# GpSimd's gathers of a group also wait for VectorE's dots two groups behind, in a five-layer graph attention kernel

## The edit

Before it issues the gathers of group q, GpSimd now also waits until VectorE has finished the dots of group q - 2 (the wait for `s_dot` at q - 1 is met by q - 1 finished groups, the last of which is q - 2). The first two groups of a layer don't have the wait. The helper `hold` is a wait followed by an increment of a semaphore that nobody waits for. Nothing is computed in another way, and the number of gathers stays.

```diff
                     if not is_first(q, RING):
 
                         hold(pool, s_wm, l * QUADS + q - (RING - 1))
+                    if not is_first(q, 2):
+                        hold(pool, s_dot, l * QUADS + q - 1)
                     half = slot // BQ
                     if is_first(q):
                         pool.tensor_copy(idx_now[:], idx[:, 0:2 * BS].rearrange("p (a c) -> p a c", a=2))
```

## The program it belongs to

```python
def hgt_conv(x, src, dst, ntype, etype, Wk, Wq, Wv, Wa, pri, att, msg, skip):
    n = x.shape[0]
    k = typed_linear(x, ntype, Wk).reshape(n, H, HD)
    q = typed_linear(x, ntype, Wq).reshape(n, H, HD)
    v = typed_linear(x, ntype, Wv).reshape(n, H, HD)
    kw = typed_linear_heads(k[src], etype, att)
    a = jnp.sum(kw * q[dst], axis=-1) * pri[:, etype].T / np.float32(np.sqrt(HD))
    amax = jax.ops.segment_max(a, dst, num_segments=n)
    ...
    ae = jnp.exp(a - amax[dst])
    w = ae / jax.ops.segment_sum(ae, dst, num_segments=n)[dst]
    m = typed_linear_heads(v[src], etype, msg) * w[:, :, None]
    h = jax.ops.segment_sum(m, dst, num_segments=n).reshape(n, D)
    h = typed_linear(h, ntype, Wa)
    alpha = jax.nn.sigmoid(skip)[ntype][:, None]
    return h * alpha + x * (jnp.float32(1.0) - alpha)
...
for l in range(L):
    h = hgt_conv(h, ...)
x = _layernorm(x + h)
```

## The kernel as it stood

| | value |
|---|---|
| median of 3 runs | 6982.6 us |
| profiled execution, its own time | 6970.61 us |
| its span | 6968.8 us |
| GpSimd busy | 4250.4 us (61%) |
| VectorE busy | 4878.0 us (70%) |
| TensorE matmuls busy | 4703.0 us (67%) |
| ScalarE busy | 3982.5 us (57%) |
| mean granted TensorE clock | 0.821 of full speed |
| edge stage of the first layer, from its first gather | about 334 to 1386 us |

### Its profile

One profiled execution on the slowest core, in us unless ns is written; L12 is line 12 of the kernel. 1 busy time (PEld: TensorE's weight loads), 2 busy tenths in 40 slices (PEclk: granted clock), 3 DMA queues, 4 the chain that ended last, 5 costly groups with the idle time before them and its releaser, 6 DMA issues.

```text
span 6968.8 us, 149271 instructions
## 1 busy us (share of the span) xinstructions
PE 4703.0 (67%) x33354; PEld 3994.9 (57%) x33355; DVE 4878.0 (70%) x13854; ACT 3982.5 (57%) x10329; POOL 4250.4 (61%) x4670
## 2 busy tenths in 40 slices
PE   2966666677666666866666669566666686666663
PEld 1855565556556555665555548455555475655552
DVE  6567777764777777557777775677777646777776
ACT  0456666634666665346666644566666346666661
POOL 0177777723777775257777741677777227777761
PEclk8978878888887887978888879788888887788877
DMA  1533333325333333343333325433333153333331
GB/s 49 235 105 105 104 104 104 101 87 198 104 104 104 103 104 91 137 159 105 104 103 103 104 63 204 119 103 103 104 104 105 58 221 105 104 104 103 104 93 37
DMA packets 273896, 775.35 MB, mean 111 GB/s; under 512 B 88672, under 2 KB 105157, under 8 KB 272709
## 3 DMA queue, kind: packets, MB, share of 16 engines
q0 software_dynamic: 199680, 545.53, 27.3%
q1 hardware_dynamic: 73668, 224.51, 8.3%
HBM read 573.87 MB, written 195.88 MB: 110 GB/s over the span
## 4 chain that ended last, share of the span: by engine, by line
PE 27%; issue 19%; DVEq 18%; DVE 15%; POOL 14%; DMA 6%; ACT 1%; POOLq 1%; ACTq 0%; SPq 0%
POOL rows L455 14%; DVEq L1082 5%; DMA rows<-table,idx_now 5%; PE ps L557 5%; DVEq L1072 5%; PE ps L650 4%; PE ps L634 4%; PE ps L655 3%; PE ps L539 3%; DVE h L953 2%; PE ps L560 2%; DVEq L232 2%; PE ps L649 1%; DVE wmsg L1048 1%; PE ps L595 1%
## 5 line engine op out<-in xcount | busy, mean ns | idle before, releaser
L455 POOL DMA_INDIRECT rows<-table,idx_now x4160 | 4010.7, 964 | 1269.9 <-issue 1112.4
L710 ACT ACTIVATE prod<-iota_n,dloc 128x128 bf16<-128x128 f32 x6240 | 1983.4, 389 | 49.8 <-issue 22.8
L649 PE MATMUL ps<-zeros,identb 128*128 128x132 bf16 x2080 | 520.0, 250 | 1628.9 <-DVE wmsg L1048 1401.8
L634 PE MATMUL ps<-qn,ohT 128*128 x8320 | 1474.0, 332 | 78.9 <-issue 50.4
L634 PEld LDWEIGHTS ps<-qn,ohT 128*128 128x128 f32 x8320 | 1291.9, 236 | 160.1 <-issue 142.9
L649 PEld LDWEIGHTS ps<-zeros,identb 128*128 128x128 bf16 x2080 | 226.7, 109 | 1802.9 <-issue 1682.0
L715 ACT ACTIVATE ohf<-prod,ones 128x512 f32<-128x512 bf16 x1040 | 750.7, 722 | 810.4 <-PE ps L655 731.8
L650 PE MATMUL ps<-wmsg,ohf 128*128 128x132 f32 x4160 | 1133.9, 362 | 0.0
L1066 DVE TENSOR_TENSOR prod<-ps,rows 128x512 f32<-128x512 f32 x1040 | 716.0, 688 | 530.2 <-DMA rows<-table,idx_now 422.8
L1044 DVE TENSOR_TENSOR wmsg<-rows,weight 128x512 f32<-128x512 f32 x1040 | 721.6, 694 | 384.6 <-issue 348.3
L655 PE MATMUL ps<-wmsg,ohf 128*128 128x132 f32 x4160 | 982.4, 325 | 0.0
(11 more groups left out here) (165 smaller groups left out, 5354.7 us busy)
## 6 DMA issues: line engine op xcount, KB each, us to landing
table<-rows SPq DMA_DIRECT2D x245, 768.0 KB, 3.3
rows<-table,idx_now POOLq DMA_INDIRECT x4160
rows<-in_node_type SPq DMA_DIRECT2D x5, 3072.0 KB, 9.4
out<-h SPq DMA_DIRECT2D x1, 3072.0 KB
wk<-in_L_gnn_Wk SPq DMA_DIRECT2D x20, 48.0 KB
wq<-in_L_gnn_Wq SPq DMA_DIRECT2D x20, 48.0 KB
wv<-in_L_gnn_Wv SPq DMA_DIRECT2D x20, 48.0 KB
wa<-in_L_gnn_Wa SPq DMA_DIRECT2D x20, 48.0 KB, 2.1
```

What stands on the lines that cost most here:

```text
L455: pool.indirect_dma_start(out=rows[:, slot, j, :], out_offset=None, in_=table, in_offset=bass.IndirectOffsetOnAxis(ap=idx_now[:, half, c:c ...
L634: last = pe.matmul(ps[:, 2 + b, j * P:(j + 1) * P], ohT[:, b, j, :], qn[:, at(ts[j]), :].rearrange("p a c -> p (a c)"), start=True, stop=True)
L649: pe.matmul(bank[:, AW:2 * AW], identb[:], zeros[:], start=True, stop=True)
L710: act.activation(squares[:, turn % 2, j * P:(j + 1) * P], iota_n[:], ACT.Square, bias=dloc[:, at(4 * q + j)], scale=-1.0)
```

## Expected

The prediction took GpSimd's gathers to pace the edge stage, and added 202 us of largest lags and 26 us of waking over 130 blocks to 6982.6 us: about 7210 us, range 7130 to 7290.

## On the chip

The kernel now needs 3.6% more time.

The kernel with the change takes 7235.3 us (median of 8 runs, 7231.4 to 7242.4), the kernel before, timed beside it, 6983.5 us. The ratio is 1.0364, with a 95% interval of 1.0352 to 1.0375: 252 us slower.

The account below looks back on a forecast made before the run.

Parts of the forecast that it names:

- GpSimd sets the pace, and VectorE's lag costs nothing today.: Edge stage: 4160 gathers of 964 ns pace it without real waits; VectorE falls behind beside the softmax pieces, costing nothing.
- Within a block the largest lag counts, not the sum.: Edge-stage blocks: holds such as 0.9 and 2.3 us don't add; the largest counts, and GpSimd doesn't win it back.
- In the other half the pipeline catches up, so the loss comes again in each block.: Fast half of each block: dots end about 1.6 us before gathers would ask, so the loss repeats over 130 blocks.
- 1.55 us of lag: GpSimd's wait for late dots per block, averaged over 25 blocks (0 to 3.1 us); over 130 blocks, 202 us.
- 0.2 us for waking: GpSimd's cost of waking from the wait, per block, estimated from the 0.30 us between gathers; 26 us in all.
- 0.27 us: Edge stage: the idle time the prediction gave between GpSimd's gathers, beside 964 ns each, 1.27 us in all.

## Looking back

### Why the prediction was right, and which of its terms was off

**The main cause.** GpSimd paces the edge stage, one gather each 1.27 us on average without a real pause, and the change makes it stand still until dots are done that VectorE finishes late in the half of each block that has the softmax. GpSimd's idle time before gathers rose by 263.8 us and its gathers' busy time fell by 10.9 us, which makes 252.9 us; the kernel became 252 us slower, 6983.5 to 7235.3 us. With the same wait moved back by one group, from two groups behind to three, the kernel took 6978.6 us, as before the change. So it is neither the wait as an instruction nor the dependence on VectorE as such, but that two groups are too few.

**"GpSimd sets the pace, and VectorE's lag costs nothing today."** Right. With two more scans in each block's softmax, about 1.0 us, the kernel without the wait took 7009.0 us, 29 us more, and GpSimd's idle time stayed at 1270.0 us; its gathers took 24.7 us longer, which is another effect (last section). With the wait the same work cost 138 us (7235.3 to 7373.4 us), and in the traces GpSimd's idle time grew by 122.0 us and its gathers' busy time by 19.1 us. The change turned VectorE's slack into a part of the critical path.

**"Within a block the largest lag counts, not the sum."** Right. With the wait kept for one group of eight alone the kernel took 7228.8 us, 249 us more than before the change, with 130 waits instead of 1030. Once GpSimd has been put back by the largest lag, the other groups' dots are in time.

**"In the other half the pipeline catches up, so the loss comes again in each block."** Right. The distance of one group's dots from the last, averaged over groups 32 to 191 of all layers, shows it. Over the first six groups of a ring round of 16 it sums to 34.16 us before and 34.08 us after: VectorE runs through its slow half at its own pace in both. In the next three, the catching up, it is 3.14, 4.20 and 4.26 us before, and 4.87, 4.99 and 5.02 us after. VectorE still comes to the end of its slow half as fast as ever, but then it finds no gathers in store and goes on at GpSimd's pace.

**The terms of the sum.** The prediction took 130 blocks x (1.55 us of lag + 0.2 us for waking) = 228 us; 252 us were measured. Both terms were off. The lag was averaged over 25 blocks; over all 130 blocks of the trace of the kernel before, the largest lag of a block is 1.28 us on average, with blocks without lag counted as zero. The sampled blocks came from the middle of the layers, where it is 1.51 us; in the first and last blocks of a layer it is small, and they count among the 130. The waking was estimated from the 0.30 us between gathers, and that is no measure for it: the time from the end of the dots to the start of a held gather is 0.80 us at the least, as the trace of the kernel after shows. This term was mis-sized, fourfold. It also holds groups whose dots end up to 0.8 us before the gathers would start, which weren't counted. With 0.80 us added to each block's largest lag, and blocks that remain below zero counted as zero, the trace of the kernel before gives 1.97 us a block, 130 x 1.97 = 256 us, against 263.8 us of new idle time. The same count on the kernel without the wait but with the doubled scans gives 2.92 x 130 = 380 us, and with the wait GpSimd idles 385.7 us more (1270.0 to 1655.7 us). The two errors in the prediction offset each other in part, which was luck: the lag was put too high by 36 us (202 against 166 us), and the waking too low by 64 us (26 us against the 90 us that it adds in this count).

**One figure was misread.** The prediction gave the idle time between gathers as 0.27 us, which is only the part put down to issue (1112.4 us / 4160). All of it is 1269.9 us / 4160 = 0.305 us, and only with that do the 0.964 us of a gather make the 1.27 us that it went on with. Its sum doesn't use the 0.27 us.

**Was it TensorE's clock?** TensorE's mean granted clock fell from 0.821 to 0.804 of full speed, and its matmuls' busy time rose by 139 us. This is a companion and not the cause, as far as the traces tell: VectorE's dots in the slow half, which use TensorE's products, come at the same distances as before (34.08 us against 34.16 us), and it is GpSimd that stands idle. With the wait one group further back the clock was 0.823 and the time that of the kernel before. What the clock would have been at an equal pace wasn't run.

**What stays open.** The blocks differ: in the middle of the first four layers the first block of a ring round (16 groups, two blocks) lags by 2.4 to 2.7 us and the second by 0.9 to 1.1 us, in the last layer by 1.3 and 0.0 us. VectorE idles for 3.1 to 3.7 us, put down to issue, where its loop over the ring rounds starts over, which lies in the first block alone and goes with the larger lag there. That it is the reason wasn't tried. It doesn't explain why the last layer is milder, since it is as long there.

### What to carry to other kernels

On the engine that sets the pace, a wait costs the largest lag of what it waits for within one period, plus the waking, however little that producer is busy on average (VectorE 70% of the span), as long as the producer catches up again within the period. Before adding one, line up the consumer's natural start with the producer's end over a whole period of the schedule: here the dots end, averaged over the middle of the layers, from 1.7 us before to 2.2 us after the gathers' own start, depending on the place in the 16 groups, and 3.1 us after it at the most. A distance of three groups instead of two, 5.0 us more room, made the same wait free, so the depth of a pipeline is chosen by the worst phase, not by the mean.

### What the runs showed of the hardware

A GpSimd gather that is woken by VectorE starts 0.80 us behind the end of the VectorE instruction, while one gather follows another after 0.30 us. A wait that is already met adds nothing to those 0.30 us.

A gather takes 0.946 us in the median but up to 1.47 us, and the long ones go with one VectorE instruction, the multiply that weights the messages (`TENSOR_TENSOR` to `wmsg`, 0.69 us, both of its inputs in SBUF), and with which of the two starts first. Here is a long gather in the trace of the kernel before, which started 0.04 us behind the start of that multiply:

```profile
843.80 0.69 DVE L1044 TENSOR_TENSOR wmsg<-rows,weight 128x512 f32<-128x512 f32 x1 [0.27 <-issue]
843.84 1.46 POOL L455 DMA_INDIRECT rows<-table,idx_now  x1 [0.30 <-issue]
844.40 0.17 DVE L1048 COPY wmsg<-weight 128x16 f32<-128x16 f32 x1
844.48 0.84 DVE L964 TENSOR_SCALAR oh<-iota_nb,dloc 128x128 bf16<-128x128 bf16 x4
```

This one started 0.10 us ahead of the multiply, with the same copy and comparisons beside it, and isn't long:

```profile
1059.96 0.94 POOL L455 DMA_INDIRECT rows<-table,idx_now  x1 [0.30 <-issue]
1060.06 0.69 DVE L1044 TENSOR_TENSOR wmsg<-rows,weight 128x512 f32<-128x512 f32 x1 [0.19 <-issue]
1060.67 0.23 DVE L1048 COPY wmsg<-weight 128x16 f32<-128x16 f32 x1
1060.75 0.74 DVE L964 TENSOR_SCALAR oh<-iota_nb,dloc 128x128 bf16<-128x128 bf16 x4
```

In the kernel before, 228 of the 4160 gathers start 0.04 to 0.50 us behind the start of such a multiply, and every one of them ends 1.50 to 1.52 us behind that start, 84 with a one-hot comparison (`TENSOR_SCALAR` to `oh`) beside them and 144 without. The 300 gathers that start ahead of the multiply and run past the end of the copy behind it take 0.945 us on average and 0.952 us at the most.

In the kernel with the doubled scans and without the wait more gathers start just behind the multiply, and nearer to its start. Those that start less than 0.6 us behind it take, over 0.946 us each, 64.3 us in all before (307 gathers) and 89.3 us with the doubled scans (361 gathers). That is 25.0 us, and all other gathers together change by 0.3 us. (In the kernel with the wait three groups behind, whose time is that of the kernel before, it is 70.5 us for 332 gathers, so some 6 us of such a difference can come with no change of the time.) So the two scans shifted VectorE's phase against GpSimd, and with a pacing engine that has no slack this is the 24.7 us of longer gathers. This is read from overlaps; no run changed the multiply or the phase alone.

The copies and the one-hot comparisons are the obvious rivals. The Trainium skill has a lock of this kind (page "SBUF — State Buffer", section "SBUF: two separate sides"): while VectorE runs a copy or a `tensor_scalar` in a two-port mode, GpSimd is locked out of the port pair that both share and can't write descriptors. The long gathers here aren't shown to come from it. In the kernel before, the 93 gathers that overlap the copy to the weighted rows but not the multiply took 0.961 us on average and 0.987 us at the most, and the 330 that overlap one-hot comparisons but neither of the two took 0.957 us on average and 1.016 us at the most.
